# A vision block with attention and experts: three-product queries and keys, two more flip copies on ScalarE, rotated sums on GpSimd, narrow first zeroes and a new order

## The edit

- `query_key` no longer makes fp32 products of `wat` and `dT`. ScalarE casts both to fp32r (`matrix_high`, `centred_high`), GpSimd subtracts the cast from the matrices (`matrix_low`), VectorE from the features (`centred_low`), and TensorE makes three fp32r products for each of before. `xhi` and `xlo`, which the expert stage uses later, hold the features meanwhile.
- Of the ten flip copies of a half, VectorE keeps two (5 and 9) instead of four.
- The sums `rotated_queries(1)` and `rotated_keys(1)` of the second half go from VectorE to GpSimd.
- The zero products at the start: 32 of 16 columns instead of 3 of 256.
- The orders of all four queues in the attention stage are changed.

```diff
--- before.py
+++ after.py
@@ -47,7 +47,7 @@
 
 FQ = 4
 NF = -(-L // FQ)
-FLIP_DVE = (3, 5, 7, 9)
+FLIP_DVE = (5, 9)
 FLIP_ACT = tuple(n for n in range(NF) if n not in FLIP_DVE)
 
 NV = 3
@@ -58,7 +58,7 @@
 RS = 128
 RST = 500
 
-WARM_UP, TAIL_FILL = 3, 4
+WARM_UP, TAIL_FILL = 32, 4
 
 NE = NSH + E
 RING = 4
@@ -112,6 +112,8 @@
 
         attn = ExitStack()
         wat = sb("wat", [128, 4, MC, D], F32, attn)
+        wah = sb("wah", [128, 2, MC, D], F32R, attn)
+        wal = sb("wal", [128, 2, MC, D], F32R, attn)
         cosr = sb("cosr", [128, TH], F32, attn)
         sinr = sb("sinr", [128, TH], F32, attn)
         rst = sb("rst", [QT, 2, NV], F32, attn)
...
@@ -365,23 +369,26 @@
 
             def query_key(t, mat, s):
                 bank = QK_BANKS[t][mat]
-                pe.wait_ge(wat_in[mat], 16)
-                pe.wait_ge(d_ready, t + 1)
+                pe.wait_ge(wah_ready, mat + 1)
+                pe.wait_ge(wal_ready, mat + 1)
+                pe.wait_ge(dhi_ready, t + 1)
+                pe.wait_ge(dlo_ready, t + 1)
                 if t and mat:
 
                     pe.wait_ge(table_ready, 4)
                     pe.wait_ge(rst_ready, 2)
                 for m in range(MC):
-                    mm = nc.tensor.matmul(ps[:, bank + s, 0:TH],
-                                          wat[:, mat, m, s * 128:(s + 1) * 128], dT[:, m, half(t)],
-                                          start=(m == 0), stop=(m == MC - 1))
+                    for k, (w, x) in enumerate(((wah, xhi), (wah, xlo), (wal, xhi))):
+                        mm = nc.tensor.matmul(ps[:, bank + s, 0:TH],
+                                              w[:, mat, m, s * 128:(s + 1) * 128], x[:, m, half(t)],
+                                              start=(m == 0 and k == 0), stop=(m == MC - 1 and k == 2))
                 if s == MC - 1:
                     mm.then_inc(qk_done, 1)
 
-            def keep_clock(count, bank):
+            def keep_clock(count, bank, columns=256):
 
                 for _ in range(count):
-                    nc.tensor.matmul(ps[:, bank, 0:256], idle[:, 0:128], idle[:, :], start=True, stop=True)
+                    nc.tensor.matmul(ps[:, bank, 0:columns], idle[:, 0:128], idle[:, 0:columns], start=True, stop=True)
 
             def embed(t, c):
                 if t or c == 0:
@@ -594,7 +601,7 @@
                 mm.then_inc(row_done, 1)
 
             pe.wait_ge(idle_ready, 1)
-            keep_clock(WARM_UP, 0)
+            keep_clock(WARM_UP, 0, 16)
             embed(0, 0)
             embed(0, 1)
             embed(0, 2)
@@ -611,34 +618,35 @@
             embed(1, 5)
             spread_rs(0, 0)
             query_key(0, 0, 0)
+            mean(0, 1)
             query_key(0, 0, 1)
-            mean(0, 1)
             query_key(0, 1, 0)
             query_key(0, 1, 1)
+            variance(0, 1)
             query_key(1, 0, 0)
-            variance(0, 1)
             query_key(1, 0, 1)
             spread_rs(0, 1)
             scores(0, 0)
             query_key(1, 1, 0)
+            query_key(1, 1, 1)
             scores(0, 1)
-            query_key(1, 1, 1)
+            values(0, 0)
             scores(0, 2)
-            values(0, 0)
+            values(0, 1)
             turn(0, 0)
             turn(0, 1)
-            values(0, 1)
             turn(0, 2)
             scores(1, 0)
             turn(0, 3)
             scores(1, 1)
             flip(0, 0)
             flip(0, 1)
+            flip(0, 2)
             scores(1, 2)
-            flip(0, 2)
             flip(0, 3)
             values(1, 0)
             turn(1, 0)
+            values(1, 1)
             flip(0, 4)
             flip(0, 5)
             turn(1, 1)
@@ -646,23 +654,22 @@
             turn(1, 2)
             flip(0, 7)
             flip(0, 8)
-            values(1, 1)
+            turn(1, 3)
             flip(0, 9)
-            turn(1, 3)
+            flip(1, 0)
+            flip(1, 1)
             context(0, 0)
             context(0, 1)
-            flip(1, 0)
-            flip(1, 1)
             flip(1, 2)
             flip(1, 3)
-            project(0)
             flip(1, 4)
             flip(1, 5)
+            project(0)
             flip(1, 6)
             flip(1, 7)
-            mean(1, 0)
             flip(1, 8)
             flip(1, 9)
+            mean(1, 0)
             context(1, 0)
             variance(1, 0)
             context(1, 1)
@@ -868,6 +875,11 @@
                                         rs_all(1, t).unsqueeze(1).broadcast_to([128, MC, TH]),
                                         ALU.mult).then_inc(xn_ready, 1)
 
+            def centred_low(t):
+                dve.wait_ge(dhi_ready, t + 1)
+                nc.vector.tensor_tensor(xlo[:, :, half(t)], dT[:, :, half(t)],
+                                        xhi[:, :, half(t)].bitcast(F32), ALU.subtract).then_inc(dlo_ready, 1)
+
             def split_x(t):
                 dve.wait_ge(xhi_ready, t + 1)
                 nc.vector.tensor_tensor(xlo[:, :, half(t)], xn[:, :, half(t)],
@@ -963,64 +975,60 @@
             embed(0)
             feature_pairs(0, 0)
             centre(0, 0)
+            centred_low(0)
             deviation(0, 0)
             embed(1)
             feature_pairs(0, 1)
             tables(0)
+            centre(0, 1)
             shuffle(0, 0)
+            centred_low(1)
             cosine(0, 0)
-            centre(0, 1)
             shuffle(0, 1)
             rotated_queries(0)
+            deviation(0, 1)
             cosine(0, 1)
-            deviation(0, 1)
             rotated_keys(0)
             tables(1)
+            shuffle(1, 0)
             score_copy(0, 0, 0)
             score_copy(0, 0, 1)
             cosine(1, 0)
-            shuffle(1, 0)
+            shuffle(1, 1)
             score_copy(0, 1, 0)
             score_copy(0, 1, 1)
-            shuffle(1, 1)
-            rotated_queries(1)
+            cosine(1, 1)
             score_copy(0, 2, 0)
             score_copy(0, 2, 1)
-            cosine(1, 1)
-            rotated_keys(1)
             softmax_top(0, 0)
             softmax_top(0, 1)
             softmax_bottom(0, 0)
-            softmax_bottom(0, 1)
             score_copy(1, 0, 0)
             score_copy(1, 0, 1)
+            softmax_bottom(0, 1)
             softmax_top(0, 2)
             score_copy(1, 1, 0)
             score_copy(1, 1, 1)
             softmax_top(0, 3)
-            softmax_bottom(0, 2)
             score_copy(1, 2, 0)
             score_copy(1, 2, 1)
-            flip_copy(0, 3)
+            softmax_bottom(0, 2)
             softmax_bottom(0, 3)
             softmax_top(1, 0)
             flip_copy(0, 5)
+            softmax_bottom(1, 0)
             softmax_top(1, 1)
-            flip_copy(0, 7)
-            softmax_bottom(1, 0)
+            softmax_top(1, 2)
             flip_copy(0, 9)
             softmax_bottom(1, 1)
-            softmax_top(1, 2)
+            softmax_bottom(1, 2)
+            softmax_top(1, 3)
             context_add(0, 0)
-            softmax_bottom(1, 2)
             context_add(0, 1)
-            softmax_top(1, 3)
-            flip_copy(1, 3)
             softmax_bottom(1, 3)
+            flip_copy(1, 5)
             residual(0)
-            flip_copy(1, 5)
             feature_pairs(1, 0)
-            flip_copy(1, 7)
             flip_copy(1, 9)
             centre(1, 0)
             deviation(1, 0)
@@ -1173,6 +1181,14 @@
                                          "p a (c h) -> p a c h", h=2)[:, :, :, 0],
                                      ACT.Copy, scale=col(C_OM, 1)).then_inc(ctx_half, 1)
 
+            def centred_high(t):
+                act.wait_ge(d_ready, t + 1)
+                nc.scalar.copy(xhi[:, :, half(t)], dT[:, :, half(t)]).then_inc(dhi_ready, 1)
+
+            def matrix_high(mat):
+                act.wait_ge(wat_in[mat], 16)
+                nc.scalar.copy(wah[:, mat, :, :], wat[:, mat, :, :]).then_inc(wah_ready, 1)
+
...
             def split_x(t):
                 act.wait_ge(xn_ready, t + 1)
                 nc.scalar.copy(xhi[:, :, half(t)], xn[:, :, half(t)]).then_inc(xhi_ready, 1)
@@ -1221,69 +1237,77 @@
             patch_high(4)
             patch_high(5)
             squares(0, 0)
+            centred_high(0)
+            matrix_high(0)
             root(0, 0)
+            matrix_high(1)
             split_high(0, 0)
             copy_rst(0)
-            split_high(1, 1)
-            split_high(2, 2)
+            centred_high(1)
             squares(0, 1)
             root(0, 1)
+            load_table(1, ACT.Exp)
             spread_even(0)
             spread_odd(0)
-            load_table(1, ACT.Exp)
             copy_rst(1)
             score_copy(0, 0, 0)
             score_copy(0, 0, 1)
+            split_high(1, 1)
             score_copy(0, 1, 0)
             score_copy(0, 1, 1)
+            spread_even(1)
             score_copy(0, 2, 0)
             score_copy(0, 2, 1)
-            spread_even(1)
```

(70 more changed lines are left out.)

## The program it belongs to

```python
h = tok(x, W, b, class_token, pos_embedding)          # (16, 37, 256)
h = h + attn(layernorm(h), w_q, w_k, w_v, w_o, rel_emb)
h = h + ffn(layernorm(h), gate_w, gate_bias, w_gate, w_up, w_down, sh_gate, sh_up, sh_down)

# attn(x): B, L = 16, 37; HEADS, DIM_PER_HEAD = 16, 16
q, k, v = shape(x @ w_q.T), shape(x @ w_k.T), shape(x @ w_v.T)
q, k = rotary(q) / 4, rotary(k)                        # oe = xe*c - xo*s, oo = xe*s + xo*c
rel = rel_emb[clip(pos[None, :] - pos[:, None], -32, 32) + 32]
scores = einsum('bhqd,bhkd->bhqk', q, k) + einsum('bhqd,qkd->bhqk', q, rel)
attn = softmax(where(causal, scores, -1e18))
ctx = einsum('bhqk,bhkd->bhqd', attn, v) + einsum('bhqk,qkd->bhqd', attn, rel)
out = ctx.transpose(0, 2, 1, 3).reshape(B, L, 256) @ w_o.T

# ffn(h): sigmoid gate, best 4 of 8 groups, best 8 experts, weights normalised and scaled by 2.5
routed = einsum('tei,ehi->th', silu(h w_gate) * (h w_up) * combine, w_down)
out = routed + silu(h @ sh_gate.T) * (h @ sh_up.T) @ sh_down.T
```

## The kernel as it stood

| what | value |
|---|---|
| time, median of 3 runs | 250.99 us (250.73 to 251.48) |
| the profiled execution's own time | 251.92 us |
| its span in the profile | 250.1 us |
| PE (TensorE) busy | 240.8 us, 96% of the span |
| PEld (its weight loads) busy | 225.1 us, 90% |
| DVE (VectorE) busy | 145.9 us, 58% |
| ACT (ScalarE) busy | 121.8 us, 49% |
| POOL (GpSimd) busy | 91.9 us, 37% |
| granted TensorE clock, whole span | 1.00 |

### Profiler output for the unedited kernel

The page is one execution under the profiler, slowest core; times in us unless marked ns, Lnnn a source line. Parts: engine busy times, 40 slices in busy tenths (PEclk is TensorE's granted clock), DMA queues, the critical chain, the costliest instruction groups (busy, mean ns, idle before and its releaser), DMA issues.

```text
span 250.1 us, 6430 instructions
## 1 busy us (share of the span) xinstructions
PE 240.8 (96%) x2149; PEld 225.1 (90%) x2149; DVE 145.9 (58%) x324; ACT 121.8 (49%) x255; POOL 91.9 (37%) x106
## 2 busy tenths in 40 slices
PE   7999998999799999999999999999999999999995
PEld 5877677987678999999999999999999999999994
DVE  1837899888363945655544645554464545456435
ACT  4223777767426546545345444534544453445430
POOL 1327252435405436533324243333424333342431
DMA  6970001212200006855535534444465455442002
GB/s 246 355 278 25 22 26 42 54 39 81 66 3 0 3 13 205 281 150 149 157 114 142 186 115 130 164 154 111 148 161 137 129 151 166 111 153 56 1 0 97
DMA packets 13907, 28.91 MB, mean 116 GB/s; under 512 B 1519, under 2 KB 4131, under 8 KB 13891
## 3 DMA queue, kind: packets, MB, share of 16 engines
q1 hardware_dynamic: 13459, 27.87, 36.4%
q10 hardware_dynamic: 432, 0.84, 0.9%
HBM read 27.33 MB, written 0.68 MB: 112 GB/s over the span
## 4 chain that ended last, share of the span: by engine, by line
PE 88%; DVE 4%; DMA 2%; issue 2%; ACT 1%; SPq 0%; DVEq 0%
PE ps L547 43%; PE ps L563 22%; PE ps L473 3%; PE ps L493 2%; PE ps L393 2%; DMA em<-emb 2%; PE ps L456 2%; PE ps L439 2%; PE ps L506 2%; PE ps L375 2%; PE ps L427 1%; PE ps L361 1%; DVE turned L808 1%; PE ps L575 1%; PE ps L337 1%
## 5 line engine op out<-in xcount | busy, mean ns | idle before, releaser
L1404 POOL TENSOR_TENSOR ac<-gu,cb 128x296 f32<-128x296 f32 x68 | 58.9, 868 | 98.5 <-DVE gu L887 98.5
L547 PE MATMUL ps<-xhi,whi 128*128 128x296 f32 x264 | 78.8, 298 | 0.1
L547 PE MATMUL ps<-xlo,whi 128*128 128x296 f32 x264 | 78.7, 298 | 0.0
L547 PE MATMUL ps<-xhi,wlo 128*128 128x296 f32 x264 | 78.6, 298 | 0.0
L887 DVE TENSOR_TENSOR gu<-sg,ps 128x296 f32<-128x296 f32 x68 | 31.2, 459 | 47.4 <-ACT sg L1196 44.4
L1196 ACT ACTIVATE sg<-ps 128x296 f32<-128x296 f32 x66 | 27.6, 418 | 53.4 <-PE ps L547 49.7
L547 PEld LDWEIGHTS ps<-xhi,whi 128*128 128x128 f32 x264 | 49.6, 188 | 0.7 <-issue 0.7
L547 PEld LDWEIGHTS ps<-xlo,whi 128*128 128x128 f32 x264 | 49.7, 188 | 0.0
L547 PEld LDWEIGHTS ps<-xhi,wlo 128*128 128x128 f32 x264 | 49.6, 188 | 0.0
L880 DVE TENSOR_TENSOR wlo<-wst,whi 128x768 fp32r<-128x768 f32 x30 | 28.7, 958 | 25.9 <-ACT whi L1184 25.9
L1184 ACT CAST whi<-wst 128x768 fp32r<-128x768 f32 x34 | 28.3, 836 | 26.2 <-PE ps L563 26.2
(11 more groups left out here) (122 smaller groups left out, 278.0 us busy)
## 6 DMA issues: line engine op xcount, KB each, us to landing
wst<-wexp SPq DMA_DIRECT2D x34, 384.0 KB, 4.0
cb<-combine SPq DMA_DIRECT2D x31, 296.0 KB, 3.7
wat<-wattn SPq DMA_DIRECT2D x4, 256.0 KB, 6.5
em<-emb SPq DMA_DIRECT2D x6, 144.0 KB, 6.1
em<-emb ACTq DMA_DIRECT2D x3, 272.0 KB, 4.7
em<-emb SPq DMA_DIRECT2D x3, 272.0 KB, 4.4
ve<-rel_v SPq DMA_DIRECT2D x1, 666.0 KB
out<-oT SPq DMA_DIRECT2D x4, 148.0 KB, 1.9
```

The costliest lines, as they stand in the source:

```text
L547: mm = nc.tensor.matmul(ps[:, 2 * pair + mat, 0:TH], w[:, slot, a:a + 128], x[:, m, half(t)], start=(k == 0), stop=(k == 3 * MC - 1))
L1404: nc.gpsimd.tensor_tensor(ac[:, r, :], gu[:, r if place is None else place, :], cb[:, slot, half(t)], ALU.mult).then_inc(act_ready, 1)
```

## Measured

The kernel now needs 4.4% more time.

The changed kernel takes 262.03 us (median of 4 runs, 261.51 to 262.42) against 250.86 us before (250.71 to 251.48): 11.2 us more, a ratio of 1.0439 with a 95% interval of 1.0411 to 1.0467. The profiled execution took 262.3 us with a span of 260.4 us, 10.3 us more than the span of 250.1 before.

A forecast was written before the change was run, and what follows sets the result against it. Bounds before the first gate and up products: matmul queue, VectorE during query/key rotation, late second-half softmax and flips. Start 0.9 - queries and keys 1.0 - flips 0.9 = -1.0 us, from 251.0 to 250.0 us; range 248.4 to 251.7.

The forecast's parts named there:

- the price of a narrow product: Zero products at the start: 0.05 us an instruction later, 64 taking 3.2 us, or 6.4 us early; 0.9 us charged.
- the speed: Zero products at the start: 3.2 us at the later speed, 6.4 us at the early one; end expected near 7 us.
- strongest way to the other side: Start: all 64 at early speed until about 8 us, next products too; 3 us, giving 252.1 us; slower had chance 0.20.
- Queries and keys of three products: Attention stage: twelve instructions take 1.7 us against 2.01 for eight; with VectorE shedding two sums, 1.0 us gain taken.
- first half's share: First-half queries and keys: saving of 0.3 us each time hidden by VectorE, whose queue gains a subtraction of about 0.76 us.
- Late softmax and flips: Second half's last window: softmax put ahead of the context's addition, less two more flip copies on ScalarE; 0.9 us gain.
- all but the start: Queries and keys plus late softmax and flips: gains of 1.0 and 0.9 us, 1.9 us counted together.

## Looking back

### Why the prediction was wrong

The prediction forecast 250.0 us, 1 us faster; the kernel takes 262.03 us, 11.2 us slower.

**Main cause: the narrow zero products.** The change makes the start of 32 products of 128 columns of weights by 16 moving columns, 64 instructions, in place of 3 by 256. They hold TensorE from 1.20 to 15.03 us, 13.83 us instead of 2.93, and the first embedding ends 10.46 us later. With the wide zeroes put back alone the loss was gone (ratio 1.0011, 0.9981 to 1.0042); the narrow zeroes alone in the kernel before made it 261.34 us.

**The step that failed: the price of a narrow product.** The prediction took 0.05 us an instruction at full speed and 0.1 us at half speed, 3.2 to 6.4 us in all, from a chain row in which two instructions with three moving columns take 0.10 us. The measured price is 0.107 us at full speed and 0.216 us at half. It rightly said that the weights set the pace, and then read the pace from a row that does not contain it: a chain row of TensorE's products begins when they are released. Those two products' weights had been loaded while the engine waited, as the timeline of the weight loads shows:

```profile
17.98 0.42 PEld L358 LDWEIGHTS ps<-cs,rs 96*111 96x111 f32 x2
```

They begin 0.40 us ahead of the products. In a row of 64 there is no wait to hide in. That the weights set the pace was shown by cutting only their columns from 128 to 32: 3.60 us for 64 instead of 13.83, and 250.11 us. The Trainium skill, "TensorE: Matmul & The Clock Gate", section "LDWEIGHTS (loading the stationary operand)", has a weight load's time in ns as its columns divided by 1.2, which for 128 columns gives an estimate of 107 ns. The spacing of 0.107 us at full speed agrees with it; the duration that the trace prints for one such load, 191 ns, does not, and at half speed the spacing was 0.216 us.

**The second error in the same step: the speed.** The prediction expected part of the narrow products at the full speed. All 64 went at half: in the changed kernel the embedding's first products still came 0.24 us apart, and 0.13 us apart only from 18.6 us, behind the first products of 288 columns, which began at 14.87. With eight wide products ahead of them, in a kernel that took 262.69 us, the narrow ones did go at 0.107 us, and then the granted clock fell to 0.50 at 12 to 13 us with nothing but narrow products behind it. So narrow products of this shape neither raised TensorE from 1.2 to 2.4 GHz nor kept it there. The prediction's strongest way to the other side was this very mechanism, all 64 at the early speed and the next products too; it priced it at 3 us because it used the same wrong unit price. At the measured price it comes to 13.83 - 2.93 = 10.9 us less what was idle before, and 10.46 were found.

**Queries and keys of three products: 1.0 us predicted, 0.6 to 1.0 found.** With a quarter of the weights in the zeroes on both sides, fp32 queries and keys cost 0.56 us by the medians (250.89 against 251.45 us) and 0.96 us in the runs at a granted clock of 1.000; in two profiles whose embedding ended at the same time the second half's scores started 0.67 us later. Twelve instructions took 1.86 us against 2.19 for eight, the 0.3 us that the prediction had. It expected VectorE to hide the first half's share of 0.6 us; the first half's scores started 0.34 us earlier, so about half was hidden.

**Late softmax and flips: 0.9 us predicted, nothing found.** In the kernel whose narrow zeroes load 32 columns of weights the last window's probabilities started at 58.55 us instead of 59.48, 0.93 us earlier, as forecast. But 0.62 us of that was there by the start of the second half's scores (37.68 against 38.30), and at the first gate and up products, with which the expert stage begins, the lead is 73.60 - 71.79 = 1.81 us, of which 1.17 us is an idle stretch of TensorE that the kernel before has at 66.48 us. That stretch belongs to the start and not to the order: it is still there (1.10 us) in the changed kernel with its wide zeroes put back, and gone in the kernel before with narrow ones. So 0.64 us are left, the same lead as at the scores. The kernel before with narrow zeroes alone, which has neither the stretch nor a dip of the granted clock, says it without a subtraction: from the second half's scores to the first gate and up products it took 82.71 - 48.85 = 33.86 us, the new order 71.79 - 37.68 = 34.11 us.

What the softmax won was not passed on, since the chain of waits now goes through the first half's second mean. Its sum on VectorE took 1.65 us where it had taken 0.45, so that the mean started at 62.14 us against 61.94 before, although the flips were through earlier. The trace shows what ran beside that sum on GpSimd, first in the kernel before, then in the new order:

```profile
60.90 2.40 POOL L1370 TENSOR_TENSOR wlo<-wst,whi 128x768 fp32r<-128x768 f32 x1
61.17 0.45 DVE L732 TENSOR_TENSOR hs<-hT 128x296 f32<-128x296 f32 x1
```

```profile
59.95 1.81 POOL L1415 TENSOR_TENSOR wlo<-wst,whi 128x768 fp32r<-128x768 f32 x1
60.45 1.64 DVE L739 TENSOR_TENSOR hs<-hT 128x296 f32<-128x296 f32 x1
```

The earlier softmax lets GpSimd begin its subtraction for the expert weights 0.95 us earlier, ahead of the sum by 0.50 us; the sum then ends 0.33 us behind the subtraction's end. In the kernel before it was the subtraction that took longer, 2.40 us instead of 1.81. The two engines seem to hold each other up, and the new order turned that against the sum; no run was made that moves one of the two alone.

**The sum without the zeroes.** The prediction had -1.9 us for all but the start. No timed comparison with the same start on both sides shows a gain: with wide zeroes in both the ratio is 1.0011 (0.9981 to 1.0042), and with narrow zeroes in both the changed kernel takes 262.03 us against 261.34 (261.51 and 261.77 in its two runs at a clock of 0.999 and 1.000). With a quarter of the weights in the zeroes the kernel takes 250.79 us in its nine runs with a granted clock of at least 0.998, against 251.39 us for the kernel before at 1.000, but that difference of 0.6 us holds the idle stretch that goes with the start. From the end of the first embedding to the first gate and up products, two profiles without the stretch and without a dip took 82.71 - 21.92 = 60.79 us without the rest of the change and 71.79 - 11.27 = 60.52 us with it: 0.27 us, where 1.9 were counted. The size of the miss was made in the first 15 us.

### What to carry to other kernels

A row of small products costs at least the load of its weights each time; take the price from the spacing of weight loads in a long row, never from one or two products whose weights were loaded during a wait. Filler that is to keep TensorE's clock up should move many columns for each load of weights, and should be short enough to end before its data is there. And a forecast of a part that was small before has to be redone when its instruction count goes up tenfold: 64 instructions at twice the price, all at the lower clock, make the result here. Last, a gain in one stage is to be followed to the engine that it sets free: here the softmax ended earlier, and what GpSimd began because of it met the next sum on VectorE.

### What the runs showed of the hardware

- The granted clock is printed as 1.00 for the first 15 us of the changed kernel, although the weight loads of the zeroes took 333 ns and came 0.216 us apart, against 191 ns and 0.107 us from 9 to 12 us in the kernel with eight wide products ahead of them. At the start the duration of a weight load tells the level, not the printed clock.
- Products of 16 moving columns did not hold the full speed: with eight wide products ahead the granted clock was 1.00 until 12 us and 0.50 at 13 us, TensorE busy throughout and the last wide product over by 7 us.
- In the changed kernel the granted clock also fell at 39 us, after 4 us in which TensorE was busy for 3.02 us; the twelve query and key products there took 3.16 us instead of 1.86. The rows for TensorE (last three columns: granted clock, DMA share, GB/s):

```profile
35.00:37.00 2.00, 1.47 (x12) 1.00 0.07 22
37.00:38.00 1.00, 0.56 (x10) 1.00 0.07 23
38.00:39.00 1.00, 0.99 (x49) 1.00 0.07 23
39.00:40.00 1.00, 1.00 (x5) 0.55 0.13 39
```

- An idle stretch of 1.1 to 1.2 us without a visible cause stands in the second context products of the two profiled kernels that start with wide zeroes (1.17 us in the kernel before, 1.10 us with the wide zeroes put back), and in none of the profiles that start with 64 instructions or more, whichever order follows. Those two kernels also dip in clock in most runs (9 of 13 and 12 of 19 of the kernel before, 9 of 10 with the wide zeroes put back, at 0.993 or less). With 64 narrow instructions at the start it was none of 4 in the old order, and 1 of 10 and none of 10 in the two timed kernels with a quarter of the weights; the changed kernel itself had 0.993 in 2 of 4 runs. Both go with the start; what in the start decides them, the runs do not say.
